# Cross-attention's parts of q and k prepared four to six steps earlier and through another PSUM bank, and both value products of a quartet of heads in one step

### Which function is being tuned?

```python
    # _L0_attn_ref
    q = jax.nn.elu(q) + 1.0
    k = jax.nn.elu(k) + 1.0
    q = _apply_rope(q, sin, cos)
    k = _apply_rope(k, sin, cos)
    attn = jnp.einsum('bhnd,bhmd->bhnm', q, k) * scale
    attn = jax.nn.softmax(attn, axis=-1)
    attn_out = jnp.einsum('bhnm,bhmd->bhnd', attn, v)
...
def _L0_xattn_ref(memory, query, b, seq_len):
    B, S, _ = query.shape
    dh = UNITS // NUM_HEADS
    k_mem, v_mem = jnp.split(memory, 2, axis=2)
    Q = _split_heads(query, NUM_HEADS) * dh ** (-0.5)
    Kh = _split_heads(k_mem, NUM_HEADS)
    Vh = _split_heads(v_mem, NUM_HEADS)
    logits = jnp.einsum('bhqd,bhkd->bhqk', Q, Kh) + b
    valid = (jnp.arange(S)[None, :] < seq_len[:, 0:1]).astype(jnp.float32)
    logits = logits + MASK_VALUE * (1.0 - valid)[:, None, None, :]
    weights = jax.nn.softmax(logits, axis=-1)
    out = jnp.einsum('bhqk,bhkd->bhqd', weights, Vh)
    return out.transpose(0, 2, 1, 3).reshape(B, S, UNITS)
...
x = x + _L0_attn_ref(_layernorm(x), ...)
x = x + _L0_xattn_ref(ctx_2048, _layernorm(x), L0_xattn_b, itok)
x = x + _L0_ffn_ref(_layernorm(x), ...)
```

### What was edited?

For cross-attention (items from B on) the stages RAW to LO of the two halves move from lags between -22 and -14 to lags between -28 and -18, the writes from -16, -14, -13 to -21, -18, -17, and the reads from -11, -10 to -15, -14. The first half of such an item is turned through bank MB instead of XB, with waits that keep it apart from the routing and the first sums, which use MB too. In both attentions the two value products of a quartet are issued in one step. Some lags of the layer norms, the convolution and the routing move by one or two steps.

```diff
--- before.py
+++ after.py
@@ -305,18 +305,23 @@
         def ctx_count(b):
             return 16 * (b // 2 + 1)
 
-        RAW_AT, HI_AT, REST_AT, MID_AT, LO_AT = (-22, -18), (-21, -17), (-20, -16), (-18, -15), (-17, -14)
+        RAW_AT, HI_AT, REST_AT, MID_AT, LO_AT = (
+            ((-22, -18), (-28, -23)), ((-21, -17), (-27, -22)), ((-20, -16), (-26, -21)), ((-18, -15), (-25, -19)),
+            ((-17, -14), (-23, -18)))
 
         def split_at(n, lags):
 
             for u in range(2):
-                i = at(n, lags[u], 0, ITEMS)
+                i = prepared(n, (lags[0][u], lags[1][u]))
                 if i is not None:
                     yield i, u
 
-        WRITE_AT, READ_AT = (-16, -14, -13), (-11, -10)
-        STATS, AGGR, ROOT, NORM = (-54, -42), (-51, -41), (-47, -39), (-43, -32)
-        XN_TURN = -41
+        def raw_bank(i, u):
+            return MB if i >= B and u == 0 else XB
+
+        WRITE_AT, READ_AT = ((-16, -14, -13), (-21, -18, -17)), ((-11, -10), (-15, -14))
+        STATS, AGGR, ROOT, NORM = (-54, -43), (-51, -41), (-49, -39), (-45, -32)
+        XN_TURN = -42
         MASKS = -4
         Z_AT, EZ_AT, ELU_AT = (-32, -28), (-30, -26), (-29, -25)
         COS_AT, SIN_AT, ROPE_AT = (-28, -23), (-27, -22), (-26, -21)
@@ -324,11 +329,11 @@
         VALUES = V_AT + 4
         VALUE_AT = V_AT + 3
         VT_TURN = V_AT + 4
-        LEP_MID, LEP_TAPS, LEP_TURN, LEP_ADD = -16, (-14, -12, -11, -10), -1, 1
+        LEP_MID, LEP_TAPS, LEP_TURN, LEP_ADD = -16, (-14, -12, -11, -10), -2, 0
         MAX_SPLIT, MAX_TURN, MAX_COPY = HALF_H, HALF_H + 2, HALF_H + 3
         SUM_COPY, SUM_TURN, SUM_OUT = (SUM + 6, SUM + 14), (SUM + 7, SUM + 16), (SUM + 8, SUM + 18)
         R_STATS, R_AGGR, R_ROOT, R_NORM, R_TURN, R_COPY, R_LOGITS, R_MAX, R_EXP, R_GATES, R_CHOSEN, R_WEIGHTS, R_RANK, R_FITS, R_VALUES, R_INDEX = (
-            ADDED + d for d in (1, 2, 3, 9, 11, 12, 15, 16, 17, 20, 22, 24, 25, 26, 27, 28))
+            ADDED + d for d in (1, 3, 4, 9, 12, 13, 15, 16, 18, 20, 22, 24, 25, 26, 27, 28))
 
         def prepared(n, lags):
 
@@ -441,9 +446,9 @@
                 for n in range(-LEAD, END):
                     if got := unit(n, MAX_COPY, HALF_H, 2):
                         put_rows(*got)
-                    for i, side in once(n, READ_AT, 0, ITEMS):
+                    for i, side in (*once(n, READ_AT[0], 0, B), *once(n, READ_AT[1], B, ITEMS)):
                         read_parts(i, side)
-                    for i, p in once(n, WRITE_AT, 0, ITEMS):
+                    for i, p in (*once(n, WRITE_AT[0], 0, B), *once(n, WRITE_AT[1], B, ITEMS)):
                         write_part(i, p)
                     if (i := at(n, VALUES + 2, B, ITEMS - 2)) is not None:
                         load_ctx(i - B + 2)
@@ -498,10 +503,15 @@
                     else:
                         eng.wait_ge(ctx_normed, 2 * (i - B) + 2)
                     reach(eng, rest_made, 2 * i + u)
-                    if u == 0:
+                    if i >= B and u == 0:
+                        eng.wait_ge(v_copied, B)
+                        eng.wait_ge(sum_used, 2 * (i - 4) + 1)
+                        if i - 6 >= B:
+                            RD.wait(eng, "slot", i - 6 - B)
+                    else:
                         reach(eng, sum_used, 2 * (i - 4) + 2)
                     for j in range(4):
-                        ins = pe.transpose(XB[:, j * P:(j + 1) * P], raw_block(i, u, j), ident[:])
+                        ins = pe.transpose(raw_bank(i, u)[:, j * P:(j + 1) * P], raw_block(i, u, j), ident[:])
                     ins.then_inc(turned, 1)
 
                 def score_again(i, h):
@@ -536,6 +546,8 @@
                         eng.wait_ge(v_copied, min(i + 3, B - 1) + 1)
                         if i - 2 >= B:
                             RA.wait(eng, "exp1", i - 2 - B)
+                        if i + 3 >= B:
+                            eng.wait_ge(rest_made, 2 * min(i + 3, ITEMS - 1) + 1)
                     else:
                         eng.wait_ge(rest_made, 2 * min(i + 3, ITEMS - 1) + 2)
                     for tt in range(T):
@@ -582,7 +594,7 @@
                               lambda tt, k: lep[:, k, tt * P:(tt + 1) * P]).then_inc(lep_turned, 1)
                     for q in range(QUARTETS):
                         for tt in range(T):
-                            if (i := at(n, SUM + G * q + tt, 0, ITEMS)) is not None:
+                            if (i := at(n, SUM + G * q + 1, 0, ITEMS)) is not None:
                                 sum_values(i, q, tt)
                     if (i := at(n, XN_TURN, 0, B)) is not None:
                         eng.wait_ge(normed, 2 * i + 2)
@@ -629,6 +641,7 @@
                         eng.wait_ge(sum_used, 2 * min(i + 1, ITEMS - 1) + 1)
                         if b:
                             RD.wait(eng, "slot", b - 1)
+                        eng.wait_ge(rest_made, 2 * min(i + 5, ITEMS - 1) + 1)
                         for tt in range(T):
                             for k in range(K2):
                                 ins = pe.matmul(MB[:, tt * E:(tt + 1) * E], x3T[b % 2][:, k, tt * P:(tt + 1) * P],
@@ -661,7 +674,7 @@
                     eng.wait_ge(turned, 2 * i + u + 1)
                     if u == 0:
                         reach(eng, stk_st[(i - 1) % 2], 48 * ((i - 1) // 2 + 1))
-                    a.activation(part_of(i, u, 0), XB[:].rearrange("p (j n) -> p j n", n=P), ACT.Copy).then_inc(hi_made, 1)
+                    a.activation(part_of(i, u, 0), raw_bank(i, u)[:].rearrange("p (j n) -> p j n", n=P), ACT.Copy).then_inc(hi_made, 1)
 
                 def split_mid(i, u):
                     eng.wait_ge(rest_made, 2 * i + u + 1)
@@ -919,8 +932,8 @@
                     for i, u in split_at(n, REST_AT):
                         eng.wait_ge(hi_made, 2 * i + u + 1)
                         reach(eng, lo_made, 2 * (i - 1) + u + 1)
-                        v.tensor_tensor(rem_of(u), XB[:].rearrange("p (j n) -> p j n", n=P), part_of(i, u, 0), ALU.subtract)\
-                            .then_inc(rest_made, 1)
+                        v.tensor_tensor(rem_of(u), raw_bank(i, u)[:].rearrange("p (j n) -> p j n", n=P), part_of(i, u, 0),
+                                        ALU.subtract).then_inc(rest_made, 1)
                     for i, tap in once(n, LEP_TAPS, 0, B):
                         side, k = divmod(tap, K2)
                         if side == 0:
```

### Where does the old version spend its time?

One profiled execution on the slowest core, in us unless ns is written; L12 is line 12 of the kernel. 1 busy time (PEld: TensorE's weight loads), 2 busy tenths in 40 slices (PEclk: granted clock), 3 DMA queues, 4 the chain that ended last, 5 costly groups with the idle time before them and its releaser, 6 DMA issues. The chain is left out here.

```text
span 1688.0 us, 33537 instructions
## 1 busy us (share of the span) xinstructions
PE 1534.6 (91%) x11794; PEld 1236.0 (73%) x11794; DVE 855.7 (51%) x1935; ACT 731.8 (43%) x1467; POOL 891.2 (53%) x1191
## 2 busy tenths in 40 slices
PE   4799999998888888848999969999999999999997
PEld 2456666654544445427888859999999999999997
DVE  4799999988987889845443301111111111111111
ACT  3478777787876778733333211111111111111111
POOL 5666666642365667667777524444444444444443
PEclk9899999999998899979999979999999999999999
DMA  6333333347666767322210047777777777777774
GB/s 200 116 109 109 114 108 115 115 127 221 178 142 154 161 170 181 97 79 70 51 50 26 26 146 256 259 258 258 257 257 255 241 253 256 253 254 254 255 249 138
DMA packets 107985, 287.66 MB, mean 170 GB/s; under 512 B 28356, under 2 KB 84868, under 8 KB 93412
## 3 DMA queue, kind: packets, MB, share of 16 engines
q1 hardware_dynamic: 81252, 262.51, 47.4%
q0 software_dynamic: 26624, 23.76, 8.4%
HBM read 234.90 MB, written 49.82 MB: 169 GB/s over the span
## 5 line engine op out<-in xcount | busy, mean ns | idle before, releaser
L809 DVE TENSOR_REDUCE nm<-bank 128x2 f32<-128x512 f32 x512 | 346.8, 684 | 65.1 <-PE bank L475 64.1
L1327 POOL DMA_INDIRECT out<-yse,idx x128 | 184.8, 1444 | 362.0 <-DVE yse L1430 323.8
L1439 DVE TENSOR_TENSOR gTe<-bank,sge 128x480 f32<-128x480 f32 x128 | 84.2, 658 | 569.8 <-ACT sge L1415 569.8
L657 ACT ACTIVATE ex<-bank 128x512 f32<-128x512 f32 x512 | 300.5, 596 | 122.8 <-PE bank L512 121.3
L475 PE MATMUL bank<-kT,qT 99*128 99x256 bf16 x1024 | 204.5, 282 | 52.7 <-DMA kT<-biasT 38.9
L1415 ACT ACTIVATE sge<-bank 128x480 f32<-128x480 f32 x128 | 73.0, 570 | 388.9 <-PE bank L1370 388.9
L1370 PE MATMUL bank<-xgT,ew 128*128 128x160 f32 x1536 | 222.8, 302 | 6.6 <-DMA ew<-in_ew 5.6
L475 PEld LDWEIGHTS bank<-kT,qT 99*128 99x128 bf16 x1024 | 78.3, 100 | 197.0 <-issue 84.3
L1370 PE MATMUL bank<-xgT,arena 128*128 128x160 f32 x1536 | 219.3, 299 | 1.4 <-DMA arena<-in_ew 1.4
L1370 PEld LDWEIGHTS bank<-xgT,ew 128*128 128x128 f32 x1536 | 212.8, 192 | 10.2 <-issue 9.3
L1370 PEld LDWEIGHTS bank<-xgT,arena 128*128 128x128 f32 x1536 | 211.2, 190 | 1.6 <-issue 1.6
(11 more groups left out here) (164 smaller groups left out, 2187.9 us busy)
## 6 DMA issues: line engine op xcount, KB each, us to landing
ew<-in_ew SPq DMA_DIRECT2D x32, 2304.0 KB, 8.5
arena<-in_ew SPq DMA_DIRECT2D x32, 2304.0 KB, 8.4
stk<-stg SPq DMA_DIRECT2D x96, 256.0 KB
qT<-stk SPq DMA_DIRECT2D x96, 256.0 KB
kT<-stk SPq DMA_DIRECT2D x96, 256.0 KB
cx<-in_ctx SPq DMA_DIRECT2D x16, 512.0 KB, 5.3
rows<-row SPq DMA_DIRECT2D x16, 320.0 KB
xt_dram<-xnT SPq DMA_DIRECT2D x16, 256.0 KB
```

What stands on the lines that cost most here:

```text
L657: a.activation(ex[:, h % (2 * G), :], bank[2 + h % 2][:], ACT.Exp, scale=float(D) ** -0.5)\
L809: v.tensor_reduce(nm[:, :, h], bank[h % 2][:].rearrange("p (t n) -> p t n", t=T), AX, ALU.max, negate=True).then_inc(max_found, 1)
L1327: pl.indirect_dma_start(out=y, out_offset=bass.IndirectOffsetOnAxis(ap=idx[k][:, c:c + 1].bitcast(U32), axis=0), in_=yse[par][:, c, :], in ...
L1439: v.tensor_tensor(gTe[par][:, half * HALF:(half + 1) * HALF], bank[2 * half][:, 0:HALF], sge[half][:], ALU.mult).then_inc(e_gated, 1)
```

### What were the times without the change?

| | |
|---|---|
| median of 3 runs | 1695.31 us (1693.59 to 1705.36) |
| the profiled execution | 1689.8 us, span 1688.0 us |
| busy share of the span: PE, DVE, ACT, POOL | 91%, 51%, 43%, 53% |
| DMA, mean over the span | 170 GB/s |

### What did the forecast say?

VectorE was taken to become cross-attention's limit once the wait for the parts was gone. The terms -30 us (earlier reads), -4 us (merged products) and +1 us (bank MB) sum to -33 us: 1662 us, range 1640 to 1688 us.

### What happened to the run time?

New time over old: 1.0378, so slower.

The changed kernel took 1758.98 us (median of 4 runs, 1757.25 to 1765.24) against 1696.82 us before: a ratio of 1.0378, 95% interval [1.0344, 1.0412]. That is 62 us slower. Its profiled execution has a span of 1757.7 us at a mean granted clock of 0.940, against 1688.0 us and 0.966.

What follows compares the result with a forecast made beforehand.

Steps and rivals of the forecast that it cites:

- Step 1: Cross-attention: first scores' wait for stacked k, 37.8 us in 320 us, is on the path; reads four steps earlier remove most.
- Step 2: Cross-attention: without the wait it runs at self-attention's VectorE share, 0.932, gaining about 30 us over the stage.
- Step 3: Both attentions: merging value products saves 0.17 us of TensorE in each of 128 quartets, 22 us, counted as 4 us gained.
- Step 4: Bank MB, shared with routing by a margin of one step, may cost 1 us.
- The strongest other side: Both attentions: merged value products starve VectorE, 51 us lost against 30 gained, ending at 1716 us; slower by over 1%: 0.06.

### Why was the prediction wrong?

The prediction was 1662 us, faster by 33 us; measured were 1758.98 us, slower by 62 us.

**The main cause.** The rows of maxima for the second eight heads and the reads of the next item's parts go through one in-order queue, SyncE's. Before, the rows came first. The four steps by which the reads moved took them past the rows, from steps 5 and 6 of an item to steps 1 and 2, with the rows at step 3. TensorE then waited for the rows 85.8 us in 320 us of cross-attention, 6.6 us an item, where it had waited 37.8 us, 2.5 us an item, for the parts. Most of this is time before the issue: in the mean of 17 items (the last of self-attention and the 16 of cross-attention) the rows were issued 5.2 us after they were copied, and 0.1 us before the change. With the reads two steps later and so behind the rows again, and all else of the change kept, the kernel took 1659.55 us, 0.9844 of the kernel before, and that wait was 1.4 us. With the reads in the same step as the rows and issued ahead of them, it was back at 62.1 us and the kernel at 1738.3 us.

**Step 1, the first scores' wait for the parts is on the path, and an earlier read removes it: right.** It has no row in the changed kernel. In the kernel with the reads behind the rows, two steps earlier than before and not four, 11.6 us of it are left, 18.4 us less than with the merged products alone (30.0 us), and the kernel is 19.3 us faster than that one.

**Step 2, cross-attention then runs at VectorE's share of self-attention, a gain of about 30 us: the step that failed.** It priced the move of the reads by its lead alone, and put at nothing, without a reason, what the reads pass in SyncE's queue. The missing term is a new wait of 6.6 us an item, and cross-attention took 398.5 us instead of 323.4 us. The 30 us were also too large once the order was mended: there cross-attention took 305.6 us, 17.8 us less, and 4.9 us of that came with the merged products alone (318.5 us). VectorE's busy share from its first to its last maximum rose from 0.85 to 0.91 (276.8 of 305.6 us), not to 0.932. That this kernel gained 29 us in all, near the forecast 33 us, is luck: the earlier parts gave 19 us for a forecast 29 us with the shared bank, the products 10 us for 4 us.

**Step 3, the merged value products gain 4 us: right in sign, too small.** Alone they gave 10 us (0.9941 [0.9924, 0.9958]). The forecast took the 0.17 us of idle weight loads for a part of the 0.57 us of a group, but in the row they stand ahead of it: the 0.57 us are 0.16 us of weight loads and 0.41 us idle. In the timelines a quartet takes 1.00 us of TensorE instead of twice 0.57 us, and 1.21 us instead of 1.48 us with the idle time ahead counted. That is 0.14 to 0.27 us, or 18 to 35 us over 128 quartets, of which 10 us came through. VectorE's idle time before its maxima fell from 18.4 us to 13.5 us from 100 to 350 us; the lumpy step cost it nothing. The Trainium skill says in "TensorEngine Tiling (Array Packing)", section Key Properties, that "Changing tiling mode (not just tile) drains the TensorE". The idle weight loads before and behind the narrow value products, 0.17 to 0.21 us and 0.41 us, agree in kind, and merging removes one such pair a quartet; no run here separates a drain from other causes.

**Step 4, the shared bank MB costs 1 us: not contradicted.** The turn into MB has no row among the waits of TensorE, and the kernel at 1659.55 us uses it too. Its own cost was not measured.

**The strongest other side was the wrong one.** It had the end at 1716 us through merged products that starve VectorE. The products alone made the kernel faster, and the changed kernel with its products apart took 1761.72 us, so the loss was nowhere in them.

**How far the sum closes.** Over the whole span the wait for the rows (qT<-nmT) is 97.4 us for 4.2 us, and that for the parts (kT<-biasT) is gone, 38.9 us: +54 us. Of this 4.4 us stand in the last item of self-attention, which still ends 7.8 us earlier. In cross-attention the waits make +50 of the +75 us. The other 25 us weren't measured by themselves. A part of them is the clock. After one such wait of 7.88 us, in which TensorE stood idle, the granted clock is 0.50 from 552.6 to 554.0 us, TensorE's lower level of 1.2 GHz, and pairs of scores are shown at 0.61 to 0.64 us instead of 0.38 us. The mean granted clock from 400 to 720 us is 0.82 for 0.93.

### What carries over to other kernels?

Moving a transfer earlier in an in-order queue moves it past everything that stood in between: list what the queue issues between the old place and the new one, and when each of those is needed. A small transfer that is made late and needed soon belongs ahead of large ones that are needed late. The place within a step can matter more than several steps of lead: here the whole change lost 62 us with its reads at one place, and gained 29 us with them two steps later. Giving the small transfer another engine's queue mends the order but is paid for on that engine, so it needs one with time to spare.

### What did the runs show of the hardware?

- Most of the delay of small transfers behind large ones arose before their issue. In one item of the changed kernel SyncE issued six reads of 256 KB, the bias and two stores from 538.38 to 544.2 us, and only then three transfers of 4 KB that had been ready at 538.32 us. In the mean of 17 items the small ones were issued 5.2 us late.
- In that item the score that needs those three starts 8.4 us after the first of them is issued (544.23 to 552.63 us); over the items with a stall it is 4.3 to 10.6 us. With the reads in the rows' own step and ahead of them it is 8.2 us in one item (511.73 to 519.89 us). The Trainium skill says in "DMA: Bandwidth & Descriptors", section Two DMAs through the same engine are not ordered, that descriptors of one queue of one DMA engine start in order. The delay does not contradict that, and the rows issued from ScalarE beside the same reads were waited for only 6.4 us in 320 us. How much of the delay after the issue is the queue's order and how much the load on the 16 engines was not measured.
- An issue occupies the issuing engine for about 0.65 us, on ScalarE as on SyncE (three took 1.94 us and 2.07 us). The Trainium skill, in the same page's section Issuing engines are not separate DMA queues, calls the time that another engine's issue saves "usually small relative to the DMA itself". For these 4 KB rows it was not small in its effect. ScalarE was busy 80 of 100 us in self-attention, and six issues an item, about 4.2 us of idle time, cut the maxima from 100 to 350 us from 189 to 168; in cross-attention, where the rows no longer stood behind the reads, the same move took 65.0 us off the stage (333.5 for 398.5 us).
